# Far lags of a convolution moved from TensorE to ScalarE and VectorE, and three weight splits moved to GpSimd

## The edit

The first-half input is copied from the T4 banks to a new tile XH. ScalarE writes lag 4 of every chunk into the banks of the second half; VectorE adds lags 5 to 7 for chunks 0 and 1, and TensorE keeps lags 5 to 7 of chunks 2 and 3 as matmuls that add to what lies in the bank. The splits of the first two chunks of gate weights and of the experts' A matrices go from VectorE to GpSimd. ScalarE rounds the second chunk later, and three bank numbers change.

```diff
-    order = [... (("T4", 2), 4), (("T4", 3), 5), (("YH", 1, 0), 6), (("YH", 1, 1), 7)]
+    order = [... (("T4", 2), 4), (("T4", 3), 6), (("YH", 1, 0), 7), (("YH", 1, 1), 5)]
...
@@ TensorE
             def lag_products(h, c, lags, first, last):
                 o = begin(("YH", h, c // 2)) if first and c % 2 == 0 else psum(("YH", h, c // 2))
+                if h == 1 and lags == rest:
+                    pe.wait_ge(lags_begun, KC)
...
-            near, far = list(range(LAGS // 2)), list(range(LAGS // 2, LAGS))
+            near, rest = list(range(LAGS // 2)), list(range(LAGS // 2 + 1, LAGS))
...
+            pe.wait_ge(half_copied, 2)
             for c in range(KC):
                 lag_products(0, c, near, True, True)
             tokens2(2)
             tokens2(3)
-            lag_products(1, 0, far, True, False)
             mixed(0)
             mixed(1)
-            lag_products(1, 1, far, True, False)
-            lag_products(1, 2, far, True, False)
-            lag_products(1, 3, far, True, False)
+            lag_products(1, 2, rest, False, False)
+            lag_products(1, 3, rest, False, False)
+            pe.wait_ge(lags_added, 2)
             for t in (2, 3):
                 pe.wait_ge(*emptied(("T4", t)))
             for c in range(KC):
                 lag_products(1, c, near[3:], False, False)
             tokens3(0)
...
@@ ScalarE
             for t in (0, 1):
                 high_tile("T4", t, xt_high)
+            for t in (0, 1):
+                act.wait_ge(*emptied(("T4", t)))
+                act.copy(xh[:, :, P * t:P * (t + 1)],
+                         psum(("T4", t))[:, :].rearrange("p (c n) -> p c n", c=KC)).then_inc(half_copied, 1)
             act.activation(small[:, 32:33], minus_magic, ACT.Silu)
+            act.wait_ge(half_copied, 2)
+            for c in range(KC):
+                x, at = ("YH", 1, c // 2), HALF * (c % 2)
+                act.wait_ge(bank_free[bank_of[x]], turn_of[x] - 1)
+                act.activation(psum(x)[:, at:at + HALF], xh[:, c, :], ACT.Identity,
+                               scale=lagw[:, c, LAGS // 2:LAGS // 2 + 1]).then_inc(lags_begun, 1)
...
             chunk_high(0)
-            chunk_high(1)
             mixed_silu(0, 0)
             mixed_silu(0, 1)
             for t in (2, 3):
                 high_tile("T4", t, xt_high)
+            chunk_high(1)
...
@@ VectorE
-            def chunk_low(f):
-                dve.wait_ge(ring_high, f + 1)
-                dve.tensor_tensor(ring[:, f + 1, 1, :], STG[:, 2048 * f:2048 * f + CH], ring[:, f + 1, 0, :].bitcast(F32),
-                                  ALU.subtract).then_inc(ring_split, 1)
+            def lags_more(c):
+                x, at = ("YH", 1, c // 2), HALF * (c % 2)
+                dve.wait_ge(lags_begun, 2)
+                for l in range(LAGS // 2 + 1, LAGS):
+                    skip = SQ * (l - LAGS // 2)
+                    dst = psum(x)[:, at + skip:at + HALF]
+                    last = dve.scalar_tensor_tensor(out=dst, in0=xh[:, c, 0:HALF - skip], scalar=lagw[:, c, l:l + 1], in1=dst,
+                                                    op0=ALU.mult, op1=ALU.add)
+                    if l + 1 < LAGS:
+                        link(last)
+                last.then_inc(lags_added, 1)
             scales(4, 2, 4, 1e-5)
             normalise(nxm, 2, 4)
-            chunk_low(0)
+            lags_more(0)
+            lags_more(1)
             for t in (2, 3):
                 low_tile("T4", t, xt_high, 4 * T + t + 1)
             mixed_added(0)
             mixed_added(1)
             scales(5, 0, 2, 1e-5)
             normalise(nx, 0, 2)
-            chunk_low(1)
             for t in (0, 1):
                 low_tile("T5", t, xt_high, 5 * T + t + 1)
-            dve.wait_ge(agu_high, 1)
-            dve.tensor_tensor(agu[:, 1, :], STG[:, 6144:7200], agu[:, 0, :].bitcast(F32), ALU.subtract).then_inc(agu_split, 1)
...
@@ GpSimd
+            def chunk_low(f):
+                pool.wait_ge(ring_high, f + 1)
+                low_rest(ring[:, (f + 1) % 3, 1, :], STG[:, 2048 * (f % 2):2048 * (f % 2) + CH], ring[:, (f + 1) % 3, 0, :]).then_inc(ring_split, 1)
+            pool.wait_ge(normed, 5 * T)
+            chunk_low(0)
+            pool.wait_ge(normed, 5 * T + 2)
+            chunk_low(1)
+            pool.wait_ge(agu_high, 1)
+            low_rest(agu[:, 1, :], STG[:, 6144:7200], agu[:, 0, :]).then_inc(agu_split, 1)
             pool.wait_ge(normed, 6 * T)
```

More of the change, by code:

```diff
@@ L138, in mixer_order @@
 def mixer_order():
-    order = [(("YH", 0, 0), 2), (("YH", 0, 1), 3), (("T4", 2), 4), (("T4", 3), 5), (("YH", 1, 0), 6), (("YH", 1, 1), 7)]
+    order = [(("YH", 0, 0), 2), (("YH", 0, 1), 3), (("T4", 2), 4), (("T4", 3), 6), (("YH", 1, 0), 7), (("YH", 1, 1), 5)]
     return order + [(("TY", 0), 0), (("TY", 1), 1), (("T5", 0), 0), (("T5", 1), 1), (("TY", 2), 4), (("TY", 3), 5)]
@@ L217, in perceiver_blocks @@
         YM = place("YM", F32, 2048, M + 4096)
+        XH = place("XH", F32, 1024, M + 28672)
         LAGS_RAW = place("LAGS_RAW", F32, 512, M + 35328)
@@ L295, in perceiver_blocks @@
         exp_made, states_made, lags_made = sem("exp_made"), sem("states_made"), sem("lags_made")
+        half_copied, lags_begun, lags_added = sem("half_copied"), sem("lags_begun"), sem("lags_added")
         rates_made, lag_tiles, lag_tiles_rest = sem("rates_made"), sem("lag_tiles"), sem("lag_tiles_rest")
@@ L381, in perceiver_blocks @@
         lag_tile[1].append(LAGL3[:, :].rearrange("p (l n) -> p l n", l=LAGS))
+        xh = XH[:, :].rearrange("p (c n) -> p c n", c=KC)
         ym = YM[:, :].rearrange("p (c n) -> p c n", c=KC)
@@ L2184, in _ @@
             for f in range(2, NF):
-                pool.wait_ge(ring_high, f + 1)
-                low_rest(ring[:, (f + 1) % 3, 1, :], STG[:, 2048 * (f % 2):2048 * (f % 2) + CH], ring[:, (f + 1) % 3, 0, :]).then_inc(ring_split, 1)
+                chunk_low(f)
                 if f == 2:
```

## What the kernel has to compute

```python
def _L1_attn_ref(x, delta, alpha, beta, gamma):      # x: (8, 64, 512) after a layernorm
    p = sigmoid(delta) * sigmoid(alpha); q = 1.0 - p
    vander = exp(arange(L) * log(q))
    k = einsum('dnl,dn->dl', p * beta * vander, gamma * scale)   # one weight per feature and lag
    out = irfft(rfft(x) * rfft(k))[..., :L]                      # out[i] = sum over l <= i of k[l] * x[i - l]
    return silu(out)
...
x = x + mixer(layernorm(x))
x = x + moe_lora_mlp(layernorm(x))   # gates Wg, Wu with 8 low-rank experts, Ag and Au, then Wd
```

## Baseline

| | |
|---|---|
| time, median of 3 runs (us) | 552.73 (552.39 to 553.16) |
| time of the profiled execution (us) | 552.34 |
| span in its trace (us) | 550.5 |
| TensorE matmul busy (us, share of span) | 532.3 (97%) |
| VectorE busy | 360.2 (65%) |
| ScalarE busy | 281.3 (51%) |
| GpSimd busy | 166.6 (30%) |
| granted TensorE clock, mean over the span | 1.0 |
| chain that ended last, by engine | PE 71%, DVE 18%, ACT 7% |

### Profiler output for the unedited kernel

One profiled execution on the slowest core, in us unless ns is written; L12 is line 12 of the kernel. 1 busy time (PEld: TensorE's weight loads), 2 busy tenths in 40 slices (PEclk: granted clock), 3 DMA queues, 4 the chain that ended last, 5 costly groups with the idle time before them and its releaser, 6 DMA issues.

```text
span 550.5 us, 7737 instructions
## 1 busy us (share of the span) xinstructions
PE 532.3 (97%) x2890; PEld 428.7 (78%) x2890; DVE 360.2 (65%) x710; ACT 281.3 (51%) x518; POOL 166.6 (30%) x200
## 2 busy tenths in 40 slices
PE   6999999999999999999999989989999999999997
PEld 3666787867788876788787778779987888878875
DVE  5888469878879985665574578779767353575400
ACT  5786623497855247554454463544245554763200
POOL 5213630503755033222121136200022433596000
PEclk9999999999999999999999999999999999999999
DMA  8504324260070304204020020301004341210011
GB/s 329 231 2 154 124 105 154 76 229 2 0 296 1 130 35 158 100 1 163 1 97 1 0 96 1 144 2 54 1 1 188 143 147 68 61 46 0 1 38 38
DMA packets 8100, 47.08 MB, mean 86 GB/s; under 512 B 896, under 2 KB 1280, under 8 KB 5120
## 3 DMA queue, kind: packets, MB, share of 16 engines
q1 hardware_dynamic: 8064, 46.59, 22.8%
HBM read 45.54 MB, written 1.05 MB: 85 GB/s over the span
## 4 chain that ended last, share of the span: by engine, by line
PE 71%; DVE 18%; ACT 7%; issue 2%; POOL 1%; DMA 1%; DVEq 0%; ACTq 0%
PE bank L486 13%; PE bank L488 12%; PE bank L487 12%; PE bank L583 2%; PE bank L498 2%; PE bank L824 2%; PE bank L865 2%; PE bank L1082 2%; PE bank L1080 2%; PE bank L1081 2%; PE bank L1049 2%; PE bank L1051 2%; PE bank L1050 2%; DVE CONST L1550 1%; PE bank L571 1%
## 5 line engine op out<-in xcount | busy, mean ns | idle before, releaser
L2166 POOL TENSOR_SCALAR PW<-PW,CONST 128x256 f32<-128x256 f32 x64 | 29.8, 479 | 115.2 <-DVE CONST L1923 106.9
L2087 POOL TENSOR_TENSOR RING<-STG,RING 128x512 fp32r<-128x512 f32 (+1 forms) x27 | 32.0, 1214 | 74.6 <-DVE NX L1576 40.3
L2022 DVE TENSOR_TENSOR STG<-STG,bank 128x512 f32<-128x512 f32 x33 | 22.5, 685 | 42.1 <-ACT STG L1482 42.1
L1414 ACT ACTIVATE PW<-bank,CONST 128x256 f32<-128x256 f32 x32 | 15.2, 474 | 46.8 <-DVE CONST L1905 46.7
L486 PE MATMUL bank<-XT,RING 128*128 128x512 f32 (+1 forms) x104 | 37.5, 360 | 0.2 <-issue 0.2
L487 PE MATMUL bank<-XT,RING 128*128 128x512 f32 (+1 forms) x104 | 37.1, 357 | 0.0
L488 PE MATMUL bank<-XT,RING 128*128 128x512 f32 (+1 forms) x104 | 37.1, 357 | 0.0
L1482 ACT ACTIVATE STG<-bank 128x512 f32<-128x512 f32 x33 | 19.7, 597 | 28.0 <-PE bank L488 14.7
L721 PE MATMUL bank<-FCT,XT 128*128 128x512 f32 x128 | 31.2, 396 | 0.4 <-DVE X L1723 0.2
L749 PE MATMUL bank<-PJT,HT 128*128 128x512 f32 x128 | 30.4, 394 | 0.9 <-ACT HB L1304 0.7
L486 PE MATMUL bank<-WO,CC 128*128 128x512 f32 x64 | 26.6, 416 | 2.3 <-DVE CC L1523 1.3
(11 more groups left out here) (330 smaller groups left out, 1616.8 us busy)
## 6 DMA issues: line engine op xcount, KB each, us to landing
STG<-in_queries SPq DMA_DIRECT2D x4, 2176.0 KB, 9.0
STG<-in_mlp SPq DMA_DIRECT2D x11, 704.0 KB, 4.2
STG<-in_values SPq DMA_DIRECT2D x4, 1280.0 KB, 6.3
STG<-in_fc SPq DMA_DIRECT2D x4, 1024.0 KB, 5.9
STG<-in_pj SPq DMA_DIRECT2D x4, 1024.0 KB, 4.9
STG<-in_fold_qk SPq DMA_DIRECT2D x1, 2048.0 KB, 9.8
STG<-in_fold_vo SPq DMA_DIRECT2D x1, 2048.0 KB, 7.4
WDF<-in_wd SPq DMA_DIRECT2D x2, 1024.0 KB, 7.4
```

The lines of the kernel that those rows point to most:

```text
L2022: dve.tensor_tensor(hh[k % 2], sg[k % 2], bank[bank_of[x] + 1][:, :], ALU.mult).then_inc(*freed(x))
L2087: last = pool.tensor_tensor(dst[:, s], raw[:, s], high[:, s].bitcast(F32), ALU.subtract)
L2166: last = pool.tensor_scalar(pw[:, b % 4, i, :], pw[:, b % 4, i, :], mxs[:, u + 4 + i:u + 5 + i], 1.0, ALU.mult, ALU.mult)
```

## Timing with the edit

Run time stayed within half a per cent, up by 0.37%.

The changed kernel takes 554.23 us (median of 6 runs, 553.81 to 555.36) against 552.56 us for the kernel before, timed beside it (6 runs, 551.90 to 553.16). The ratio is 1.0037, with a 95% interval of 1.0027 to 1.0048: slower, by 1.7 us between the medians. The ratio stands for 2.0 us, its interval for 1.5 to 2.7 us. The span of the profiled execution went from 550.5 to 551.8 us, although TensorE's busy time fell from 532.3 to 530.1 us and VectorE's from 360.2 to 357.9 us. GpSimd's rose from 166.6 to 176.2 us.

The account below looks back on a forecast made before the run. The prediction took VectorE, not TensorE, to set the pace around the change. VectorE's 0.45 us delay less 0.27 us idle gave about 0.2 us, added to 552.73 us: 552.9 us, range 551.9 to 554.8.

Parts of the forecast that it names:

- slower by over 0.2%: Whole kernel: one of three outcomes, chance 0.24, beside 0.63 for within 0.2% and 0.13 for faster by over 0.2%.
- TensorE's relief would not reach the end: Ahead of the mixer's second half: TensorE loses 3.5 us of products, but VectorE's chain ends the stretch and cannot use that.
- VectorE's six scale-and-add steps take about 2.0 us: On VectorE before the residual add: six dependent steps replace a 1.53 us split, so the add starts about 0.2 us later.
- the idle 0.27 us: VectorE's idle time before its residual add, taken off the 0.45 us by which VectorE gets later.
- TensorE would pause for about 4 us: TensorE before 387.4 us: the 3.5 us of removed products become a pause of about 4 us.
- ScalarE's new steps are paid for by idle time and by a copy made later: ScalarE before the second mixed tile: 1.20 us to spare and one chunk's copy given away about pay for its new steps.
- what follows, near lags and gates, keeps its order and length: Behind the changed stretch: near lags and gates unchanged, so only about 0.2 us is added to 552.73 us.
- the strongest way to a slower end: TensorE after a 4 us pause: lower clock, next 24 products, about 2.9 us, take twice as long, giving 555.8 us.

## Review

### Why the prediction was right about the work and had the clock in the wrong place

The main cause of the 1.7 us is the clock. The change takes far-lag products from TensorE that had been filling its time until VectorE finishes the normalised tiles for the MLP. With them gone TensorE waits 3.83 us instead of 0.25 us, and after that pause the chip grants it about half its clock: 0.54 in the next 3.7 us, where 15 products of 256 columns start 0.21 us apart instead of 0.12. That costs 1.50 us of the 1.69 us that the stretch grew by. With the same pause filled by 30 unused matmuls the kernel took 552.63 us, 1.0007 times the kernel before (0.9999 to 1.0016), and the clock stayed at 1.0.

The measured 554.23 us lie within the predicted range of 551.9 to 554.8 us, but not by the working that gave 552.9 us: that explains 0.2 of the 1.7 us. The outcome, slower by over 0.2%, had been given a chance of 0.24.

- That TensorE's relief would not reach the end, because a chain on VectorE sets it (splits of the input tiles, add to the residual, statistics, normalising): right. The distance from the first lag product to the transposes that wait for this chain was 14.41 us before and 14.60 after.
- That VectorE's six scale-and-add steps take about 2.0 us, the split they replace 1.53, and the chain gets 0.2 us longer after the idle 0.27 us is used up: right, in part by luck; the steps took 2.09 us, which is 0.56 us more than the split, but there were 0.37 us to use up and not 0.27 (from the start of the low tiles to the add it took 1.56 us before and 1.19 after), so 0.19 us of delay were left.
- That TensorE would pause for about 4 us: right; the last product ahead of the pause started at 382.87 and the next work at 386.98, with 3.83 us of idle time between.
- That ScalarE's new steps are paid for by idle time and by a copy made later: right; its wait for the second mixed tile went from 1.20 to 0.45 us.
- That "what follows, near lags and gates, keeps its order and length", which made the sum 552.73 + 0.2 us: this is the step that failed. The order held, the length did not. From the transposes to the first gate product it took 7.08 us instead of 5.58, for the same work.
- The lower clock after the pause stood in the prediction as the strongest way to a slower end, with 555.8 us: the mechanism was right, and it was the main case. No row of the kernel before could show it: behind its first matmul TensorE never waited for longer than 1.0 us. Its size was too large, since all 24 products were taken at half speed (2.9 us); the clock came back after about 15 of them, and the cost was 1.5 us.

The second part of the change plays no role: with the splits alone moved to GpSimd the kernel took 552.42 us, 1.000 times the kernel before (0.9991 to 1.0010). Nor is it anything that the new steps do: the kernel before with its far lags merely left out, which has no new step at all, took 553.84 us, 1.0029 times the time of before (1.0018 to 1.0040), with a pause of 4.31 us and a granted clock of 0.50 behind it.

### What to carry to other kernels

Work that fills an engine's wait for another costs no time where it stands, and taking it away yields a longer wait instead (here 3.83 us for 0.25 us); move the work that stands behind the wait into it, and the saving appears (here the same work in another order took 549.98 us, 0.9953 times the kernel before). On TensorE the longer wait can cost more than nothing: where a change opens a pause of some microseconds, count the products behind it at the lower clock, and look at the granted clock in windows cut at the pause, since a mean over the span hides it (0.996 here).

### What the runs showed of the hardware

A strict part of a kernel can be slower than the kernel: leaving out 48 matmuls cost 1.6 us, and adding 30 unused ones to the changed kernel gave its loss back. In the changed kernel with 24 products moved from behind the pause into it, a wait of 0.95 us left the granted clock at 1.0; waits of 3.83 and 4.31 us went with a fall to 0.5. What lies between was not tried. The moment of the fall differed: about 0.3 us after TensorE had begun to work again in the changed kernel (1.00 throughout its pause), and about 2 us into the pause in the kernel without far lags (1.00 in 382.20 to 384.20 us, 0.57 in the next 0.5 us, 0.50 after that). The stretch behind the pause grew by 1.50 us in the one and 2.03 us in the other, and the loss differed between executions of one program: the ten of the kernel without far lags took 552.67 to 555.26 us, with mean clocks of 0.996 and 0.991 at these two ends. Nor is a lower clock peculiar to these two kernels: three of the 27 executions of the kernel before had a mean of 0.996 or 0.997 and took 553.0 to 553.5 us, where the median is 552.26 us. And GpSimd's subtractions, 3.5 us for a chunk of gate weights, ran beside VectorE's work without lengthening its rows (0.68 us for the add of a mixed tile, 0.69 us before). The first of them in the changed kernel:

```profile
377.71 3.50 POOL L2108 TENSOR_TENSOR RING<-STG,RING 128x512 fp32r<-128x512 f32 x3 [16.89 <-DVE NXM L1591]
```
